# A two-layer decoder on 8 cores: order of transfers, conversions and products in the opening of the first attention

### Which function is being tuned?

```python
q = jnp.einsum('bsd,hdk->bhsk', x, w_q)
k = jnp.einsum('bsd,hdk->bhsk', x, w_k)
v = jnp.einsum('bsd,hdk->bhsk', x, w_v)
scores = jnp.einsum('bhqk,bhmk->bhqm', q, k) / sqrt(64)
weights = jax.nn.softmax(scores, axis=-1)
z = jnp.einsum('bhqm,bhmk->bhqk', weights, v)      # heads joined to b, s, h*k
x = layernorm(x + x + z @ w_o)
# then: cross-attention on ctx, experts, attention (diagonal), cross-attention, experts
```

### What does the change do?

The first piece of `wk` is issued by ScalarE's queue, not by the sync engine's. The three matmuls of the first key projection wait one by one, each for its own operands. ScalarE converts pieces 4 and 5 after the last value copy, before the first exponential. The projection of pair 2, and with it the copies and residues, goes where the other pairs have theirs, after the second step of the scores; VectorE makes the residue of piece 5 before `small_heads_kv`.

```diff
@@ -276,7 +276,7 @@
         @block.sync
         def _(sp):
             sp.dma_start(xT_in, a["xT"]).then_inc(xT_loaded, 16)
-            for (n, lo, hi), arrived in zip(PIECES, piece_in):
+            for (n, lo, hi), arrived in list(zip(PIECES, piece_in))[1:]:
                 sp.dma_start(raw[n][:, lo:hi], a[n + "A"][:, lo:hi]).then_inc(arrived, 16)
                 if n == "wv" and lo == 0:
                     sp.dma_start(ident[:], a["ident"]).then_inc(ident_in, 16)
@@ -793,9 +793,13 @@
                             ins.then_inc(s["proj"], 1)
 
                 if stage == "A":
+                    pe.wait_ge(x_split_hi, 1)
+                    pe.wait_ge(w_hi, 1)
+                    mm(ps[:, 5, :], wk[0][:, 0:P], xh, stop=False)
                     pe.wait_ge(x_split, 1)
+                    mm(ps[:, 5, :], wk[0][:, 0:P], xl, start=False, stop=False)
                     pe.wait_ge(w_lo, 1)
-                    project_k(0)
+                    mm(ps[:, 5, :], wk[1][:, 0:P], xh, start=False).then_inc(s["qk_mm"], 1)
                     pe.wait_ge(w_lo, 2)
                     project_q(0)
                 else:
@@ -847,7 +851,10 @@
                             small_heads_kv()
                         max_pair(p + 1, 1)
                         score_rows(p, 1)
-                        if more and p >= 1:
+                        if p == 0:
+                            pe.wait_ge(w_lo, 4)
+                            pe.wait_ge(w_lo_pool, 2)
+                        if more:
                             project_k(p + 2)
                             project_q(p + 2)
                         if p == last:
@@ -860,11 +867,6 @@
                         weigh(p, 1)
                         max_pair(p + 1, 3)
                         score_rows(p, 3)
-                        if p == 0:
-                            pe.wait_ge(w_lo, 4)
-                            pe.wait_ge(w_lo_pool, 2)
-                            project_k(2)
-                            project_q(2)
                         if 1 <= p < last:
                             total(p - 1)
                         if ahead:
@@ -1232,6 +1234,9 @@
                         k_hi(1)
                         q_hi(1)
                         weight_hi(3)
+                    if stage == "A" and g == 2 * nk - 1:
+                        weight_hi(4)
+                        weight_hi(5)
                 for p in range(PAIRS):
                     ahead, more = p + 1 < PAIRS, p + 2 < PAIRS
                     prob(p, 0)
@@ -1239,10 +1244,7 @@
                         keep_z(p - 1)
                     if stage == "A":
                         prob(p, 1)
-                        if p == 0:
-                            weight_hi(4)
-                            weight_hi(5)
-                        elif more:
+                        if more:
                             k_hi(p + 2)
                             q_hi(p + 2)
                         if p == 2:
@@ -1251,9 +1253,6 @@
                                 nc.scalar.copy(h[:], raw[n]).then_inc(other_hi, 1)
                         prob(p, 2)
                         prob(p, 3)
-                        if p == 0:
-                            k_hi(2)
-                            q_hi(2)
                         if ahead:
                             max_rows(p + 1)
                     else:
@@ -1281,6 +1280,7 @@
                 act.wait_ge(D_["own"], u + 1)
                 nc.scalar.activation(own[:, quarter(u)], ps[:, 4, quarter(u)], ACT.Exp).then_inc(D_["num"], 1)
 
+            act.dma_start(raw["wk"][:, 0:256], a["wkA"][:, 0:256]).then_inc(piece_in[0], 16)
             attention("A")
             transposed_hi("a", 0)
             transposed_hi("a", 1)
@@ -1506,23 +1506,19 @@
                         if ahead:
                             max_pair(p + 1, 0)
                         if p == 0:
+                            weight_lo(5)
                             small_heads_kv()
                         if ahead:
                             max_pair(p + 1, 1)
-                        if more and p >= 1:
+                        if more:
                             rows_lo("k", p + 2, KL, k_bank, KH)
                             rows_lo("q", p + 2, QL, q_bank, QH)
                         if ahead:
                             max_pair(p + 1, 2)
                         if p == PAIRS - 1:
                             reciprocal(p - 1)
-                        if p == 0:
-                            weight_lo(5)
                         if ahead:
                             max_pair(p + 1, 3)
-                        if p == 0:
-                            rows_lo("k", 2, KL, k_bank, KH)
-                            rows_lo("q", 2, QL, q_bank, QH)
                     else:
                         if ahead:
                             q_lo(p + 1)
```

### What did one profiled run look like?

How to read it: one execution, slowest core, us unless ns; L and a number is a source line. 1 busy time by engine, 2 the same in 40 slices (tenths; PEclk the granted TensorE clock), 3 DMA queues, 4 the chain that set the end, 5 groups by cost and what they waited for, 6 DMA issues and landing times.

```text
span 371.7 us, 6436 instructions; the slowest of 8 cores (367.8 to 371.7 us)
## 1 busy us (share of the span) xinstructions
PE 347.6 (94%) x2399; PEld 252.2 (68%) x2399; DVE 255.7 (69%) x528; ACT 192.0 (52%) x361; POOL 170.3 (46%) x137
## 2 busy tenths in 40 slices
PE   6889999999999889999869999989899999999994
PEld 2554545455455778878758888867577777776994
DVE  2757666776731679869798898865677877744555
ACT  2555565454542047445139999807555555632321
POOL 1108657997675733227370221143255666661401
PEclk9899999999999999999978999999999999999998
DMA  6957011001101050000172220002122212100000
GB/s 172 259 181 298 1 31 29 13 20 28 30 22 31 12 221 2 3 0 0 29 144 56 58 56 0 3 0 55 41 48 49 49 47 49 47 3 2 0 3 14
DMA packets 18838, 19.54 MB, mean 53 GB/s; under 512 B 7851, under 2 KB 15480, under 8 KB 18296
## 3 DMA queue, kind: packets, MB, share of 16 engines
q1 hardware_dynamic: 18808, 19.14, 18.6%
HBM read 12.64 MB, written 1.18 MB: 37 GB/s over the span
## 4 chain that ended last, share of the span: by engine, by line
PE 71%; DVE 13%; issue 4%; POOL 4%; DMA 4%; ACT 3%; SPq 1%; DVEq 0%; POOLq 0%; ACTq 0%
PE ps L540 66%; POOL arena L407 3%; DVE res L1633 2%; PE ps L963 2%; DMA arena<-wvA_dram 2%; PE ps L651 2%; DVE stats L1370 1%; DMA arena_r<-k_scratch 1%; DVE minus_max L1450 1%; PE ps L563 1%; DVE mv L1373 1%; DVE x L1384 1%; ACT arena L1188 1%; DMA k_scratch<-arena 1%; ACT arena L1199 1%
## 5 line engine op out<-in xcount | busy, mean ns | idle before, releaser
L540 PE MATMUL ps<-arena_r 64*128 64x512 f32 (+4 forms) x608 | 114.0, 379 | 7.1 <-DMA arena_r<-k_scratch 3.3
L540 PEld LDWEIGHTS ps<-arena_r 64*128 64x128 f32 (+2 forms) x608 | 70.3, 186 | 39.5 <-issue 16.7
L1199 ACT ACTIVATE arena<-ps 128x1024 f32<-128x1024 f32 (+1 forms) x56 | 53.9, 962 | 65.3 <-PE ps L540 65.3
L407 POOL TENSOR_TENSOR arena<-arena 128x1024 f32<-128x1024 f32 x23 | 54.7, 2378 | 19.6 <-ACT arena L1199 18.1
L540 PE MATMUL ps<-wD_h,wqB_h 128*128 128x384 f32 x245 | 58.9, 350 | 0.0
L1450 DVE TENSOR_REDUCE minus_max<-ps 128x1 f32<-128x512 f32 x64 | 40.7, 679 | 21.7 <-PE ps L540 21.4
L540 PE MATMUL ps<-arena 128*64 128x512 f32 (+2 forms) x288 | 53.8, 488 | 0.1
L540 PEld LDWEIGHTS ps<-wD_h,wqB_h 128*128 128x128 f32 x245 | 45.4, 197 | 3.1
L1328 ACT ACTIVATE arena<-ps,negm 128x512 f32<-128x512 f32 x64 | 43.0, 716 | 4.5 <-DVE negm L1709 4.3
L1709 DVE TENSOR_REDUCE negm<-ps 128x1 f32<-128x512 f32 x64 | 40.0, 680 | 4.1 <-PE ps L540 4.1
L540 PE MATMUL ps<-keyh,att_w 128*128 128x256 f32 (+2 forms) x128 | 35.4, 343 | 0.6 <-DVE arena_r L1427 0.3
(11 more groups left out here) (210 smaller groups left out, 559.3 us busy)
## 6 DMA issues: line engine op xcount, KB each, us to landing
arena_r<-arena_r SPq DMA_DIRECT2D x16, 148.0 KB, 2.3
gate_up<-gate_up_dram SPq DMA_DIRECT2D x1, 2304.0 KB, 11.9
over_all<-over_sum SPq DMA_DIRECT2D x56, 32.0 KB, 1.9
downF<-downF_dram SPq DMA_DIRECT2D x1, 1152.0 KB, 14.6
arena_r<-q_scratch SPq DMA_DIRECT2D x4, 256.0 KB
arena_r<-k_scratch SPq DMA_DIRECT2D x8, 128.0 KB
arena_r<-arena_r SPq DMA_DIRECT2D x16, 64.0 KB, 2.0
arena<-wvA_dram SPq DMA_DIRECT2D x2, 256.0 KB, 6.7
```

The source lines that it names most:

```text
L407: nc.gpsimd.tensor_tensor(acc[p % 2], first, pt[(TT * p + k) % SLOTS], ALU.add).then_inc(s["padd"], 1)
L540: return pe.matmul(out, lhsT, rhs, start=start, stop=stop, skip_group_check=True)
L1199: nc.scalar.activation(pt[i % SLOTS][0:n, 0:2 * width].rearrange("p (hh t) -> p hh t", hh=2), ps[0:n, 0:2, 0:width], ACT.Exp).then_inc(s[" ...
```

### What were the times without the change?

| what | before |
|---|---|
| median of 3 runs | 373.63 us (372.49 to 377.06) |
| profiled execution, its own time | 373.5 us |
| its span, slowest core (2) | 371.7 us |
| spans of the 8 cores | 367.8 to 371.7 us |
| granted clock, core 2 | 0.982 |
| PE busy | 347.6 us (94%) |
| DVE, ACT, POOL busy | 255.7, 192.0, 170.3 us |
| chain that ended last | PE 71%, DVE 13%, DMA 4% |
| chain, transfer `arena<-wvA_dram` | 2% |

### What did the forecast say?

TensorE was taken to bound the whole kernel (94% busy), but to wait in the first attention's opening. The terms -0.4 + 0.2 - 0.5 + 0.4 sum to -0.3 us, giving 373.3 us, range 371.3 to 375.6 us.

### Faster or slower?

The kernel needs nearly the same time, 0.45% less.

The changed kernel took 371.96 us in the median of 19 executions, the kernel before 372.69 us in as many beside it. The ratio of the two kernels is then 0.9955, with a 95% interval of 0.9934 to 0.9976: 0.45% less, about 1.7 us, and clear of the noise. Beside the experiments it was measured once more: 0.995 (0.991 to 0.9991).

A forecast was written before the change was run, and what follows sets the result against it.

The forecast's parts named there:

- One issue less ahead of the value piece, -0.4 us: Start of the first attention: the sync engine issues one transfer fewer before the first value piece, -0.4 us or less.
- Finishing the key projection half a microsecond earlier is lost behind the value piece's conversion: Start of the first attention: key products starting one by one gain nothing, since the chain waits for ScalarE's value-piece conversion.
- The conversions overfill ScalarE's gap, +0.2 us: First pair: the last pieces' two conversions, 1.57 us, move into ScalarE's 1.37 us gap before the first exponential, +0.2 us.
- -0.5 us for the projection's place: First pair: pair 2's projection moves two steps earlier, so its copies no longer precede the next pair's scores, up to -0.5 us.
- +0.4 us for the late maxima: First pair: VectorE's last residue delays the next pair's maxima; the moved projection hides most of it, +0.4 us left.
- The strongest way to slower: Late maxima hold TensorE each first-pair step, bytes limit the wv piece, the 1.95 us residue is paid in full: 375.5 us.

### Why was the prediction wrong?

It forecast 373.3 us against 373.63, -0.3 us. The slowest core gained about 1.7 us (ratio 0.9955, 0.9934 to 0.9976). The main cause is the opening: with one transfer less ahead of it in the sync engine's list the first value piece lands earlier, and TensorE no longer makes the values at half the granted clock on the late cores. The first exponential starts at 20.19 us in the mean of the cores instead of 21.30 us, and on the latest core at 20.87 instead of 23.89 us. With the key piece alone given back to the sync engine the mean span was 0.89 us longer than with the whole change (standard error 0.30), the slowest core's 1.70 us (0.57), and the latest first exponential stood at 23.35 us again. The opening is not all of it: see what stays open.

**"One issue less ahead of the value piece, -0.4 us": the step that failed, the right mechanism but mis-sized.** The piece's conversion started at 7.2 us in the mean over 32 profiled cores with the key piece on the sync engine, and at 6.6 us over 48 cores with it on ScalarE's queue: -0.6 us. The larger error was to take one core's chain for the kernel. With the key piece on the sync engine the value piece was there anywhere from 6.2 to 9.0 us. Where it was later than 8.2 us (6 of 32 cores) TensorE paused and came back at a granted clock of 0.50, and lost another 1.45 us: 13.5 us from the first value product to the first exponential, mostly 12.05 us elsewhere. The forecast's sum has no term for that. With the key piece on the other queue the latest conversion was at 7.9 us, and on none of 48 cores did the granted clock fall below 1.00 between 6 and 16 us. The metric is the slowest core, so cutting the tail counts above the mean: the slowest core's mean span fell by 2.05 us, the mean core's by 1.02 us. That the pause does it is likely, not shown: with the wait filled by six matmuls that nobody reads, a core whose value products started at 10.77 us needed only 11.95 us to its exponential, but no piece was later than 7.96 us on the four cores that can be read there. The granted clock that told this stood in the profile before: 0.87 on core 2 from 9 to 22 us.

The Trainium skill says in "DMA: Bandwidth & Descriptors", section "Issuing engines are not separate DMA queues", that transfers started from several engines run on the same 16 DMA engines, so that a second issuer saves only issue time. The traces agree as far as they go: the issue came 0.48 us earlier, the piece 0.6 us in the mean (1.0 us in the one profile with the queue changed alone), and the tokens, which now shared the engines with the key piece from the start, were cast 0.8 us later (4.68 against 3.87 us with the queue changed alone).

**"Finishing the key projection half a microsecond earlier is lost behind the value piece's conversion": failed once the queue is changed.** With the key piece on the sync engine it holds: products one by one moved the first exponential not at all (21.25 against 20.99 us). But the new queue makes tokens and key piece later. With the three products waiting together, the first one then started at 6.3 us instead of 5.6; TensorE stood idle 0.6 to 1.8 us before it, and on five of eight cores its products stood 0.43 us apart instead of 0.23, up to the first value products. That gave back what the value piece had gained: 21.1 us (16 cores). With the products one by one the first starts at 5.3 us in the whole change, and the exponential at 20.3 us (32 cores). So in the traces the two parts work as one. The times cannot tell this from two parts that merely add: the queue alone was worth 0.29 us of mean span (standard error 0.15), both together 0.53 us (0.14), the products one by one nothing that showed (-0.23 us, 0.37, measured beside the new order of the first pair).

**"The conversions overfill ScalarE's gap, +0.2 us": missed, it is 0.0.** From the last value copy to the first exponential it took 1.96 us, against 1.95. The gap was measured from the last copy's end, and neighbouring instructions of ScalarE overlap by 0.10 us in the timeline at both ends of the pair.

**"-0.5 us for the projection's place, +0.4 us for the late maxima": the net right to 0.1 us, the two terms not shown one by one.** Pair 0 takes 11.41 instead of 11.58 us, within 0.02 us on every core of every profile that has the new order, -0.17 us where the sum had -0.1. On the core read, the step that now holds the projection is 1.03 us longer, the next 0.09, and the last, which held it before, 1.29 us shorter; the first of these also holds a wait of 0.41 us for maxima, so the terms do not separate. The residue of the last piece took 1.95 us beside GpSimd's 1.82 us and is on the chain; TensorE waits for maxima twice, 0.41 and 0.46 us. The Trainium skill states in "SBUF — State Buffer", section "🔬 SBUF: two separate sides", that VectorE with two SBUF inputs and a GpSimd instruction that reads SBUF hold a shared port pair in turn, the later one blocked for the whole instruction of the other. The trace fits: VectorE's residue of 768 columns began at 20.78 us inside GpSimd's 20.10 to 21.92 us and ended 0.81 us after it, while one of 512 columns with GpSimd idle took 0.70 us.

**The strongest way to slower did not come.** Its condition, that bytes and not issues set the value piece's landing, fell: the piece came earlier with the same bytes.

**What stays open.** In mean span the new order of the first pair seems worth more than its 0.17 us: 0.36 us alone (standard error 0.24), 0.49 us on top of the other two parts (0.14). From pair 1's first exponential to pair 3's all kernels take the same 23.9 us, so anything more would lie in later stages. There, with the run of added matmuls left out, 32 profiled cores without the new order and 40 with it take the same within the scatter: 312.5 and 312.4 us in the mean (standard error 0.2 each). The spread between cores there goes with the granted clock: the 9 of these 72 cores on which it fell to 0.50 for a while between 304 and 316 us of the span took 313.5 to 315.6 us from pair 3's first exponential on, the other 63 took 312.1 us in the mean. No run isolated what brings these stretches. In the slowest core's span the new order is worth 0.86 us (0.37) on top of the others, of 2.05 in all. The queue and products without the new order measured 1.0001 on one chip and 0.9943 on another, so the split between the parts is less sure than the whole.

### What carries over to other kernels?

On several cores, read the landing of the first transfers on every core before pricing a move in the issue order: the metric follows the latest core, and a late operand is paid a second time where TensorE's pause lowers its rate. When a transfer is moved to a second queue, ask which transfers it now shares the engines with, and let what waits for those start on the first operand that arrives. Compare by the mean over cores as well as by the slowest one: here its standard error was 0.1 to 0.3 us over 8 to 22 executions, where the slowest core's was 0.2 to 0.5 us.

### What did the runs show of the hardware that was not expected?

- TensorE had two slow stretches with the same pace but different records. After a pause for the value piece (2.62 us on one core, 1.89 on another, 2.37 on a third) the granted clock read 0.50. On 13 cores of the kernels with the new queue, after an idle of 0.6 to 1.2 us behind the opening's warming products, products of 512 columns stood 0.43 us apart for some 3 us and more (on two cores the half pace lasted 5.2 us) while the granted clock read 1.00. The idle does not settle it: other cores of these kernels, with 0.65 to 1.76 us of it, went on at 0.23 us apart. The pace has to be read from the starts of matmuls too.
- A pause did not always lower the clock: 1.83 us on core 0 of the kernel before left it at 1.00. After 1.89 us on core 7 it read 0.50, and so it did in the kernel with the new order of the first pair alone after 1.08 us, behind an earlier pause of 0.85 us.
- Behind the opening, half-clock stretches came at the same places of the span on some cores and not on others: between 150 and 165 us on 7 of 72 profiled cores, between 184 and 197 us on 62, between 237 and 250 us on 12, between 304 and 316 us on 9.
- The same transfer of 256 KB, the fourth issued, began to be converted between 6.4 and 9.0 us on the eight cores of one execution.
